# Attention output turned by block transposes on VectorE, one-tile causal masks added there, a unit's two score chunks in one run, and auxiliary steps spread out

### Which function is being tuned?

```python
# attention A: not causal, scores decayed by distance, keys and values rebuilt from a latent of 32
q = x @ Wq
latent_kv = (x @ Wk + x @ Wv) @ W_down_kv
k_rec, v_rec = latent_kv @ W_up_k, latent_kv @ W_up_v
scores = einsum('bhqd,bhkd->bhqk', heads(q), heads(k_rec)) * scale
scores = clip(scores) * exp(-LAMBDA_DECAY * TIME_STEP * abs(i - j))
out = einsum('bhqk,bhkd->bhqd', softmax(scores), heads(v_rec)) @ Wo

# attention B: causal, rope on q and k, one key and one value shared by all 16 heads
q, k, v = rope(x @ wq.T), rope(x @ wk), x @ wv
scores = einsum('bhqd,bkd->bhqk', q, k) / sqrt(8)
scores = where(causal, -inf, scores)
out = einsum('bhqk,bkd->bhqd', softmax(scores), v) @ wo.T

# FFN
r = sigmoid((mu_r * x + (1 - mu_r) * x_prev) @ W_r.T)
k_act = square(relu((mu_k * x + (1 - mu_k) * x_prev) @ W_k.T))
out = r * (k_act @ W_v.T)
```

### What does the change do?

- The attention output no longer goes through ScalarE copies and TensorE transposes. VectorE transposes `o_bank` by 32x32 blocks into `o_blocks` (`take_o`), divides by the sums (`scale_o`), and transposes the result by blocks once more into `o_t` (`turn_o`). The steps `o_first`, `o_second` and `o_t` on `aux` are gone. The order of heads in the rows (`row_order`) and the layouts of `v_heads` and `v_shared` change so that the blocks come out in place.
- In jobs B, the causal mask of units with one diagonal block (`u % 3 < 2`) is added by VectorE from a float32 table, ahead of the exponential. Units with two diagonal blocks keep their mask matmuls.
- TensorE issues both score chunks of a unit and then the products of the unit two before; the products stood between the chunks.
- ScalarE takes its auxiliary steps after both exponentials of a unit rather than between them. VectorE's auxiliary work is cut into smaller steps and put at other units, in jobs A and B.

```diff
     post = n > 0
     if kind_of(n) == "A":
-        steps = [(0, "norms"), (0, "pre_xt"), (1, "q"), (2, "k")]
+        steps = [(0, "pre_xt"), (1, "q"), (2, "k")]
         if post:
-            steps += [(3, "o_second"), (4, "o_t")]
+            steps += [(4, "wo")]
         if nxt == "B":
             steps += [(5, "q_swapped")]
+        steps += [(6, "norms")]
         if post:
-            steps += [(6, "wo")]
-        steps += [(7, "v")]
+            steps += [(8, "post_xt")]
+        steps += [(9, "v")]
         if post:
-            steps += [(10, "post_xt")]
-        steps += [(11, "o_first")]
-        if post:
-            steps += [(12, "ffn_k"), (13, "ffn_r"), (15, "ffn_v")]
+            steps += [(11, "ffn_k"), (12, "ffn_r"), (14, "ffn_v")]
         return steps
-    steps = [(0, "norms")]
+    steps = []
     if nxt:
         steps += [(0, "pre_xt"), (1, "q"), (2, "k")]
-    steps += [(3, "o_second"), (3, "o_t")]
+    steps += [(3, "wo")]
     if nxt:
         steps += [(4, "q_swapped")]
-    steps += [(5, "wo")]
+    steps += [(5, "norms")]
     if nxt:
-        steps += [(5, "v")]
-    return steps + [(7, "post_xt"), (8, "o_first"), (9, "ffn_k"), (9, "ffn_r"), (11, "ffn_v")]
+        steps += [(6, "v")]
+    return steps + [(7, "post_xt"), (9, "ffn_k"), (10, "ffn_r"), (11, "ffn_v")]
 
 
 AUX_PROLOGUE = ["w_sum_t", "w_lat_t", "pre_xt", "q", "w_kk", "w_vv", "k", "v"]
-AUX_TAIL = ["o_second", "o_t", "wo", "post_xt", "ffn_k", "ffn_r", "ffn_v"]
+AUX_TAIL = ["wo", "post_xt", "ffn_k", "ffn_r", "ffn_v"]
...
@@ -163,10 +173,12 @@
         norms = sb("norms", [64, 2 * B])
         v_sb = sb("v_sb", [P, TILES, P])
 
-        v_heads = sb("v_heads", [P, 2, TILES, 2, 2, GROUPS, 32])
-        v_shared = sb("v_shared", [P, 2, TILES, 2, 32])
+
+        v_heads = sb("v_heads", [P, 2, 4, TILES, GROUPS, 32])
+        v_shared = sb("v_shared", [P, 2, TILES, 4, 32])
         probs = sb("probs", [P, 4, GROUPS, S])
-        o_raw = sb("o_raw", [P, 2, S])
+
+        o_blocks = sb("o_blocks", [P, 2, S])
         inv_sum = sb("inv_sum", [P, TILES * GROUPS, 2])
...
+
+        def sum_column(quad):
+            return (2 * HD if quad < 2 else 0) + quad % 2
...
         def _(act):
-            def copy_o(n, half):
-                act.wait_ge(products_done, unit_base(n) + UNITS[kind_of(n)] // 2 * (half + 1))
-                act.activation(o_raw[:, half, :], o_bank[:], ACT.Copy).then_inc(o_copied, 1)
-
             def step(n, name):
                 dst = {"pre_xt": ln["pre"]["xt"][:, 1:1 + S], "post_xt": ln["post"]["xt"][:, 1:1 + S],
-                       "o_t": o_t[:], "ffn_r": gate[:]}.get(name)
+                       "ffn_r": gate[:]}.get(name)
                 if dst is not None:
                     act.wait_ge(aux_filled, copied(n, name))
                     fn, scale = (ACT.Tanh, 0.5) if name == "ffn_r" else (ACT.Copy, 1.0)
@@ -651,12 +662,11 @@
                 c = 2 * g + pair
                 slot = slots[c % 3]
                 dst = probs[:, g % 4, 2 * pair:2 * pair + 2, :]
-                if kind_of(n) == "A":
-                    act.wait_ge(diag_done, c + 1)
-                    scale = SCALE_A
+                if is_touched(n, u):
+                    act.wait_ge(diag_done, touched(n, u, pair))
...
@@ -665,18 +675,12 @@
 
             step(-1, "pre_xt")
             for n in range(JOBS):
-                kind = kind_of(n)
-                for u in range(UNITS[kind]):
+                for u in range(UNITS[kind_of(n)]):
                     exponentials(n, u, 0)
-                    if u == 1 and n:
-                        copy_o(n - 1, 1)
-                    if u == UNITS[kind] // 2 + 1:
-                        copy_o(n, 0)
+                    exponentials(n, u, 1)
                     for at, name in aux_steps(n):
                         if at == u:
                             step(n, name)
-                    exponentials(n, u, 1)
-            copy_o(JOBS - 1, 1)
             for name in AUX_TAIL:
...
@@ -718,16 +722,9 @@
                     pe.matmul(aux[0:32, :], norm_sum[:, 0, :], squares[:, 0, :], start=True, stop=True)
                     pe.matmul(aux[32:64, :], norm_sum[0:rows, of_k, :], squares[0:rows, 1, :], start=True, stop=True)\
                       .then_inc(aux_filled, 1)
-                elif name == "o_first":
-                    pe.wait_ge(o_copied, 2 * n + 1)
-                    tiles_of(lambda t, c: pe.transpose(aux[:, c], o_raw[:, 0, c], ident))
-                elif name == "o_second":
-                    pe.wait_ge(o_copied, 2 * n)
-                    tiles_of(lambda t, c: pe.transpose(aux[:, c], o_raw[:, 1, c], ident))
-                elif name == "o_t":
-                    tiles_of(lambda t, c: pe.transpose(aux[:, c], o_tok[:, t, :], ident))
                 elif name == "wo":
                     wo = w["wo_a"] if done_kind == "A" else w["wo_b"]
+                    pe.wait_ge(o_turned, n)
                     tiles_of(lambda t, c: pe.matmul(aux[:, c], o_t[:, c], wo, start=True, stop=True))
...
@@ -767,15 +764,14 @@
                     return
                 quad, kt = u // 3, u % 3
                 for i, rows in groups:
-                    pe.matmul(slot[:, i * S:i * S + S - kt * P], stacks[KP][buf][rows, 0, kt * P:(kt + 1) * P],
-                              stacks[QM][buf][rows, quad, kt * P:S], start=True, stop=False)
+                    last = pe.matmul(slot[:, i * S:i * S + S - kt * P], stacks[KP][buf][rows, 0, kt * P:(kt + 1) * P],
+                                     stacks[QM][buf][rows, quad, kt * P:S], start=True, stop=kt < 2)
                 if kt == 2:
                     for i, rows in groups:
                         pe.matmul(slot[:, i * S + 256:i * S + 384], stacks[KP][buf][rows, 0, 3 * P:S],
                                   stacks[QM][buf][rows, quad, 3 * P:S], start=False, stop=False)
-                for i, rows in groups:
-                    last = pe.matmul(slot[:, i * S:i * S + P], mask[:, 0, :], mask[:, 1, :], start=False, stop=kt < 2)
-                    if kt == 2:
+                    for i, rows in groups:
+                        pe.matmul(slot[:, i * S:i * S + P], mask[:, 0, :], mask[:, 1, :], start=False, stop=False)
                         last = pe.matmul(slot[:, i * S + 256:i * S + 384], mask[:, 0, :], mask[:, 1, :],
                                          start=False, stop=True)
                 last.then_inc(scores_done, 1)
...
@@ -786,18 +782,18 @@
                 pe.wait_ge(exp_done, 2 * g + 2)
                 per_quad = UNITS[kind] // 4
                 quad, part = u // per_quad, u % per_quad
-                half, second = quad // 2, quad % 2
+                half = quad // 2
                 if u == 0:
                     pe.wait_ge(v_placed, n + 1)
                 if u % (2 * per_quad) == 0 and n + half:
-                    pe.wait_ge(o_copied, 2 * n + half)
+                    pe.wait_ge(o_taken, 2 * n + half)
                 first, final = u % (2 * per_quad) == 0, u % (2 * per_quad) == 2 * per_quad - 1
                 tiles = [(part, 0, 0 if kind == "A" else part * P)]
                 if kind == "B" and part == 2:
                     tiles.append((3, 256, 3 * P))
                 for kt, col, q0 in tiles:
                     for j in range(GROUPS):
-                        v = v_heads[:, buf, kt, half, second, j, :] if kind == "A" else v_shared[:, buf, kt, second, :]
+                        v = v_heads[:, buf, quad, kt, j, :] if kind == "A" else v_shared[:, buf, kt, quad, :]
                         last = pe.matmul(o_bank[32 * j:32 * j + 32, q0:S], v, probs[:, g % 4, j, col:col + S - q0],
                                          start=first, stop=final and kt == 3)
                 last.then_inc(products_done, 1)
...
@@ -830,16 +826,16 @@
                 for u in range(UNITS[kind_of(n)]):
                     g = unit_base(n) + u
                     scores(n, u, 0)
+                    scores(n, u, 1)
                     if g >= LAG:
                         products(g - LAG)
-                    scores(n, u, 1)
                     for at, name in aux_steps(n):
                         if at == u:
                             step(n, name)
             for g in range(unit_base(JOBS) - LAG, unit_base(JOBS)):
                 products(g)
             for k, name in enumerate(AUX_TAIL):
...
@@ -857,18 +853,27 @@
 
             def diagonal(n, u, pair):
 
-                if kind_of(n) == "B":
+
+                if not is_touched(n, u):
                     return
                 c = 2 * (unit_base(n) + u) + pair
-                blocks = flat_ap(psum, 1024 * (c % 3) + P * (u % 4), (S, 2), (1, P))
+                first = kind_of(n) == "A"
+                blocks = flat_ap(psum, 1024 * (c % 3) + (P * (u % 4) if first else 0), (S, 2), (1, P))
+                table, op = ("diag_decay", ALU.mult) if first else ("diag_causal", ALU.add)
                 dve.wait_ge(scores_done, c + 1)
```

(261 more changed lines are left out.)

41 lines of the change are left out of this document (20 added, 21 removed).

### What did one profiled run look like?

How to read it: one execution, slowest core, us unless ns; L and a number is a source line. 1 busy time by engine, 2 the same in 40 slices (tenths; PEclk the granted TensorE clock), 3 DMA queues, 4 the chain that set the end, 5 groups by cost and what they waited for, 6 DMA issues and landing times.

```text
span 724.2 us, 12613 instructions
## 1 busy us (share of the span) xinstructions
PE 634.8 (88%) x5093; PEld 261.6 (36%) x5093; DVE 365.7 (51%) x1078; ACT 454.6 (63%) x545; POOL 218.0 (30%) x223
## 2 busy tenths in 40 slices
PE   5688999999998999999989979989897989989894
PEld 4422323333333323323333434433343433334463
DVE  3655656665767566565736244262524425241425
ACT  1297768888788867868864545556554554656630
POOL 4240504134151503314233151422315142241011
PEclk9998979999999989989997999979999897989998
DMA  8230301203030200200001010000101000010000
GB/s 283 99 117 1 117 1 39 80 9 110 1 117 2 102 15 24 94 1 13 22 1 34 1 34 12 24 15 15 34 16 34 1 20 28 15 34 16 1 16 18
DMA packets 30269, 29.25 MB, mean 40 GB/s; under 512 B 3168, under 2 KB 28928, under 8 KB 30080
## 3 DMA queue, kind: packets, MB, share of 16 engines
q1 hardware_dynamic: 30208, 28.41, 11.8%
HBM read 4.80 MB, written 2.10 MB: 10 GB/s over the span
## 4 chain that ended last, share of the span: by engine, by line
PE 68%; DVE 19%; ACT 6%; issue 3%; POOL 3%; DMA 0%; DVEq 0%; POOLq 0%; SPq 0%
PE o_bank L801 24%; PE scores L770 6%; PE aux_bank L709 5%; ACT probs L664 5%; PE scores L777 5%; PE scores L764 4%; PE scores L761 4%; DVE post_normed L893 3%; PE aux_bank L731 2%; PE aux_bank L734 2%; DVE scores L865 2%; PE aux_bank L705 2%; DVE post_stats L870 2%; PE aux_bank L702 2%; PE scores L807 2%
## 5 line engine op out<-in xcount | busy, mean ns | idle before, releaser
L664 ACT ACTIVATE probs<-scores 128x1024 f32<-128x1024 f32 (+1 forms) x448 | 409.6, 974 | 137.4 <-DVE scores L865 71.6
L801 PE MATMUL o_bank<-probs,v_heads 128*32 128x512 f32 x1024 | 144.9, 639 | 9.3 <-ACT o_raw L639 8.8
L865 DVE TENSOR_TENSOR scores<-scores,pack_rest 128x256 f32<-128x256 f32 x256 | 105.1, 428 | 83.6 <-PE scores L764 81.9
L801 PE MATMUL o_bank<-probs,v_shared 128*32 128x512 f32 (+3 forms) x1024 | 98.3, 482 | 0.0
L764 PE MATMUL scores<-stack 32*128 32x256 f16 (+3 forms) x512 | 77.7, 306 | 4.8 <-ACT probs L664 4.8
L564 POOL TENSOR_TENSOR act_k<-relu_k 128x512 f32<-128x512 f32 x16 | 16.6, 1039 | 176.9 <-DVE relu_k L988 176.9
L770 PE MATMUL scores<-stack 32*128 32x384 f16 (+2 forms) x384 | 67.7, 350 | 0.5 <-ACT probs L664 0.5
L761 PEld LDWEIGHTS scores<-stack 32*128 32x128 f16 x384 | 18.0, 91 | 124.0 <-ACT probs L664 91.5
L777 PE MATMUL scores<-mask 128*128 128x128 bf16 x384 | 61.2, 233 | 0.0
L761 PE MATMUL scores<-stack 32*128 32x256 f16 (+2 forms) x384 | 55.1, 286 | 4.7 <-ACT probs L664 3.9
L770 PEld LDWEIGHTS scores<-stack 32*128 32x128 f16 x384 | 18.3, 92 | 89.7 <-ACT probs L664 55.5
(11 more groups left out here) (117 smaller groups left out, 826.6 us busy)
## 6 DMA issues: line engine op xcount, KB each, us to landing
stack<-parts SPq DMA_DIRECT2D x160, 128.0 KB, 2.1
out_dram<-residual SPq DMA_DIRECT2D x8, 256.0 KB, 2.3
pack_rest<-pack_rest_dram SPq DMA_DIRECT2D x1, 1742.0 KB, 7.7
pack_fold<-pack_fold_dram SPq DMA_DIRECT2D x1, 512.0 KB, 4.8
stack<-stack SPq DMA_DIRECT2D x8, 64.0 KB, 1.9
pack_first<-pack_first_dram SPq DMA_DIRECT2D x1, 272.0 KB, 2.9
residual<-x_dram SPq DMA_DIRECT2D x1, 256.0 KB, 3.2
mask<-mask_dram SPq DMA_DIRECT2D x1, 64.0 KB, 4.1
```

What stands on the lines that cost most here:

```text
L664: act.activation(dst, src, ACT.Exp, scale=scale / (LIFT * LIFT)).then_inc(exp_done, 1)
L801: last = pe.matmul(o_bank[32 * j:32 * j + 32, q0:S], v, probs[:, g % 4, j, col:col + S - q0], start=first, stop=final and kt == 3)
L865: dve.tensor_tensor(blocks, blocks, table_ap("diag_decay", 2), ALU.mult).then_inc(diag_done, 1)
```

### How long did it take before?

| | before |
|---|---|
| median of 3 runs | 724.24 us (724.01 to 725.82) |
| profiled execution, its own time | 725.95 us |
| profiled execution, span | 724.2 us |
| mean granted TensorE clock | 0.930 |
| TensorE busy | 634.8 us (88%) |
| VectorE busy | 365.7 us (51%) |
| ScalarE busy | 454.6 us (63%) |
| GpSimd busy | 218.0 us (30%) |

### What did the forecast say?

TensorE was taken to bound both stages. From 724 us, 75 us of masks and transposes came off, 20 us was given back for latency, and 12 us came off for trips and joined chunks: 657 us, range 634 to 690 us.

### What happened to the run time?

New time over old: 0.8679, so faster.

| | before | after |
|---|---|---|
| median | 724.12 us (723.6 to 725.82, 4 runs) | 629.17 us (625.73 to 630.97, 4 runs) |
| ratio | | 0.8679, 95% interval 0.8633 to 0.8726 |
| profiled execution, span | 724.2 us | 625.7 us |
| mean granted TensorE clock | 0.930 | 0.96 |
| TensorE busy | 634.8 us | 536.5 us |

The kernel became 95 us faster.

What follows compares the result with a forecast made beforehand.

Steps and rivals of the forecast that it cites:

- what leaves TensorE shortens the span by almost its own length: Both stages: TensorE busy 37.5 of 40 us in jobs A, 34.0 in jobs B, while ScalarE and VectorE have slack.
- the masks, the largest term: Jobs B: 64 of 96 units lose their mask matmuls, at 0.64 us of TensorE a unit, 41 us.
- Turning, predicted at 34 us: Attention output: TensorE transposes removed, 2.1 us a job, 34 us over 16 jobs.
- the trips: Two-way trips of the output transposes, 4.9 us idle before one group, go; 12 us together with running both chunks together.
- estimated at 0.7: VectorE: 48 added block transposes at perhaps 0.7 us each, 34 us, which its slack would hold.
- the stated danger of 3 us: Jobs B: block transposes of 3 us or more run three slots dry, giving 740 us; slower by over 0.3%: chance 0.04.
- Both chunks in one run: Score matmuls: running both chunks together starts exponentials earlier; 12 us together with the transposes' two-way trips.
- The 20 us given back: Whole kernel: estimated 20 us of the 75 us returns as ScalarE's and VectorE's latency shows once TensorE is faster.

### Why was the prediction wrong, point by point?

The prediction took it that what leaves TensorE shortens the span by almost its own length, and added up only that. Two of its steps failed: the masks, the largest term, brought nothing, and the new places of the auxiliary steps stood at nothing without a reason. The main cause of the measured 95 us (724.12 to 629.17 us, ratio 0.8679, interval 0.8633 to 0.8726) is the part of the change for which the prediction had no term: the new units of the auxiliary steps, and VectorE's work cut and reordered to fit them. With the turning alone on the kernel before, the time was 709.6 us; with the turning and the spread steps, 637.6 us. That is 72 us, 70 of it in jobs B. The spreading was not run without the turning, so the split into 15 us for turning and 72 us for spreading holds in this order only.

- **Where the 72 us lay.** All auxiliary steps share one PSUM bank, so two of them in one unit make TensorE wait about 0.8 us while the first result is read out. With the turning alone, four such waits a job, with the one for the normed rows, left TensorE idle 26 us in stage B, and the granted clock there was 0.80 on average, about 134 us of 336 us at half of 2.4 GHz; the clock fell 1.8 us behind the wait between the output projection and V, in job after job. With the spread steps the idle time was 5.6 us, the clock 0.97, and the same matmuls were busy 261 us instead of 310 us. So 21 us are idle time and 49 us are clock. Counted from the kernel before, where stage B took 331.4 us, the turning and the spreading together took its idle time from 39.5 to 5.6 us, its busy time from 291.9 to 260.7 us, and its time at half clock from 55 to 17 us. Giving each step its own unit, and nothing else, brought 21 us net and took TensorE's busy time to 272 us; more was taken back by a new 6.3 us wait a job, 44 us in all, because VectorE's order had been left as it was.
- **How far the clock is explained.** That the gaps make the clock fall is shown as far as both vanish together and every fall seen in stage B came during a wait of 0.75 us or more or within 3 us behind one. It is not shown why the turning alone made the loss larger: the kernel before had the same short waits, and was at half clock for 55 us of stage B instead of 133 us. The Trainium skill says in "TensorE: Matmul & The Clock Gate", Part 1, that the clock is throttled by default and activity releases it; that the falls follow waits agrees with this.
- **Masks, predicted at 41 us of TensorE time.** This term failed. Putting all masks back on TensorE in the changed kernel measured a ratio of 0.8655 (0.8587 to 0.8723) against 0.8679, no difference. TensorE's busy time did rise by 30 us in stage B, but its idle time fell by 26 us: the mask additions stand in VectorE's queue, and with them TensorE's wait ahead of the normed rows' transposes was 2.1 us a job instead of 0.8 us. The clock of stage B was also lower with the masks on VectorE, 0.94 against 0.98. The 41 us were also too high as a price, since they are a union of lengths that overlap with their neighbours: from start to start the mask matmuls of a unit took 0.33 us (0.21 and 0.12 us before the next work began), 21 us over 64 units.
- **Turning, predicted at 34 us and the trips besides.** Alone it measured 15 us (ratio 0.9798, interval 0.9754 to 0.9843). Stage A gave 17 us, half of 34 as the eight jobs A should, though there the clock rose from 0.94 to 0.97 besides; in stage B the removed work was given back, as the mean clock fell from 0.92 to 0.80 and the stage took 336.0 us instead of 331.4 us. A block transpose took 0.71 us, as estimated at 0.7, so the stated danger of 3 us did not arise. "VectorE: DVE Perf Modes" of the Trainium skill, in "The three transpose paths", has VectorE turn blocks of 32x32 each in its place; the rewritten order of heads in this change fits that.
- **Both chunks in one run, predicted at 12 us together with the trips.** Undone alone it cost 8 us (0.8791 against 0.8679), and 11 us where the masks were on TensorE (0.8802 against 0.8655). The reason given, earlier exponentials, is not what the runs show: the two chunks use different row groups of the array and work side by side. A small full-height matmul that parts them, with both still ahead of the products, cost 30 us, and the same one ahead of both cost nothing that could be measured.
- **The 20 us given back for ScalarE's and VectorE's latency.** There was such a give-back, and for the masks alone it was 26 us of idle time in stage B. It did not keep the time above the range only because the missing term was larger still.

The forecast of "faster" was therefore right, but on a sum in which the largest term was missing and the largest one written down brought nothing. That the sum still came within 28 us of the measured time is luck, as the two errors lie on opposite sides.

### What carries over to other kernels?

Before the work of the bounding engine is added up, its short waits are worth a list: where in the program order two steps share one buffer, the gap recurs in every round, and the granted clock behind it can cost more than the gap (49 us against 21 us here, with the turning alone). The same gaps went with much less half clock in the kernel before, so that price has to be read from a trace each time. Work taken off an engine only counts in a stage where its idle time does not grow by as much, so read idle time and busy time of the stage together. And moving one consumer in an in-order schedule moves the waits of all that stand behind it: the new units were worth 21 us with VectorE's old order and 72 us together with its new one.

### What did the runs show of the hardware that was not expected?

- The eight score matmuls of a unit, in four groups of 32 rows, took as long as the four of one chunk in two groups: 0.33 us from start to start, against twice 0.32 us. One matmul over all 128 rows between the chunks undid it: 0.75 us for the run instead of 0.44 us with the same matmul in front.
- A TensorE that was busy 92% of a stage (309.8 of 336.0 us) was still granted only 0.80 of its clock, with a stretch of 20.5 us at half clock in each of six jobs of 44.4 us, though none of its waits there was longer than 1.5 us. Two matmuls of 512 columns took 2.02 us in such a stretch and 1.1 us outside:

```profile
560.06 2.02 PE L730 MATMUL aux_bank<-mix_k,pack_rest 128*128 128x512 f32 x2
...
576.17 1.08 PE L712 MATMUL aux_bank<-pre_xt,pack_rest 128*128 128x512 f32 x2
```
